# Two large attentions: the negated row maximum added by VectorE in the score bank, in seven of nine key chunks

**Profile.** The page is one execution under the profiler, slowest core; times in us unless marked ns, Lnnn a source line. Parts: engine busy times, 40 slices in busy tenths (PEclk is TensorE's granted clock), DMA queues, the critical chain, the costliest instruction groups (busy, mean ns, idle before and its releaser), DMA issues.

```text
span 3145.4 us, 39085 instructions
## 1 busy us (share of the span) xinstructions
PE 2424.8 (77%) x14606; PEld 1716.9 (55%) x14606; DVE 1796.7 (57%) x2915; ACT 1056.5 (34%) x1638; POOL 1536.9 (49%) x912
## 2 busy tenths in 40 slices
PE   1674899696899999457737658996969999994575
PEld 1662555486555555247537435546855555553464
DVE  5477555556455555646645665545555555556465
ACT  1122344121344444323512223431223444443334
POOL 2432678321487887315034126872226778781340
PEclk9987999798899999779857779997989999997787
DMA  3000000210000000000120010002100000000010
GB/s 95 24 1 12 26 2 3 81 41 7 21 3 13 11 3 3 11 10 14 37 82 2 1 31 7 3 3 81 41 14 14 9 6 11 3 3 10 11 36 29
DMA packets 100144, 63.77 MB, mean 20 GB/s; under 512 B 21086, under 2 KB 99192, under 8 KB 99704
## 3 DMA queue, kind: packets, MB, share of 16 engines
q1 hardware_dynamic: 99960, 61.34, 6.9%
HBM read 59.23 MB, written 2.10 MB: 19 GB/s over the span
## 4 chain that ended last, share of the span: by engine, by line
PE 67%; DVE 19%; ACT 5%; issue 3%; POOL 1%; POOLq 1%; DMA 1%; SPq 1%; DVEq 0%; ACTq 0%; PEldq 0%
PE PA L1399 13%; PE PA L1384 7%; PE PB L1384 6%; PE PTV L1349 4%; PE PA L207 4%; PE PTV L207 4%; PE PA L208 4%; PE PA L209 4%; PE PTV L208 4%; PE PTV L209 3%; PE PB L207 2%; DVE neg_max_parts L1766 2%; PE PB L209 2%; PE PB L208 2%; DVE stats L279 2%
## 5 line engine op out<-in xcount | busy, mean ns | idle before, releaser
L1227 POOL TENSOR_TENSOR p_sum<-p_sum,p 128x1024 f32<-128x1024 f32 x280 | 666.0, 2378 | 145.2 <-ACT p L1688 128.5
L1766 DVE TENSOR_REDUCE neg_max_parts<-PTV 128x2 f32<-128x1024 f32 x368 | 451.2, 1226 | 416.9 <-PE PTV L1349 416.8
L1399 PE MATMUL PA<-p,v 128*64 128x512 f32 (+1 forms) x1728 | 422.0, 603 | 6.3 <-ACT o_raw L1669 6.3
L1688 ACT ACTIVATE p<-PA 128x1024 f32<-128x1024 f32 x192 | 197.2, 1027 | 477.6 <-PE PA L1384 477.6
L408 PE MATMUL PA<-ident,XN 128*128 128x128 f32 x168 | 39.3, 424 | 255.9 <-DVE XN L354 255.9
L1399 PEld LDWEIGHTS PA<-p,v 128*64 128x64 f32 (+1 forms) x1728 | 107.2, 136 | 180.3 <-issue 132.1
L1349 PE MATMUL PTV<-k_hi,q_hi 64*128 64x512 f32 x736 | 171.5, 460 | 33.7 <-DVE neg_max_parts L1766 33.5
L1688 ACT ACTIVATE p<-PB 128x1024 f32<-128x1024 f32 x192 | 196.4, 1023 | 1.5 <-PE PB L1384 1.4
L408 PEld LDWEIGHTS PA<-ident,XN 128*128 128x128 f32 x168 | 33.9, 225 | 259.1 <-issue 134.7
L1784 DVE RECIPROCAL inv_sums<-PB 128x256 f32<-128x256 f32 x88 | 150.6, 1734 | 29.2 <-PE PB L1406 29.2
L1349 PEld LDWEIGHTS PTV<-k_hi,q_hi 64*128 64x128 f32 x736 | 70.9, 187 | 150.6 <-issue 95.1
(11 more groups left out here) (532 smaller groups left out, 7306.5 us busy)
## 6 DMA issues: line engine op xcount, KB each, us to landing
experts_raw<-in_L_ffn_w_dram SPq DMA_DIRECT2D x48, 256.0 KB, 4.2
experts_raw<-in_L_ffn_w_dram SPq DMA_DIRECT2D x12, 512.0 KB, 5.7
qk_raw<-in_L_xattn_Wq_dram SPq DMA_DIRECT2D x24, 128.0 KB, 2.3
X<-in_x_dram SPq DMA_DIRECT2D x2, 1024.0 KB, 8.0
prep_raw<-in_L_xattn_Wk_dram SPq DMA_DIRECT2D x16, 128.0 KB, 2.3
prep_raw<-in_L_xattn_Wv_dram SPq DMA_DIRECT2D x16, 128.0 KB, 2.4
prep_raw<-in_L_xattn_WqT_dram SPq DMA_DIRECT2D x16, 128.0 KB, 2.3
prep_raw<-in_L_xattn_Wo_dram SPq DMA_DIRECT2D x16, 128.0 KB, 2.5
```

The lines of the kernel that those rows point to most:

```text
L1227: pool.tensor_tensor(PS[g % 2][:], first, PR[s % R][:], ALU.add).then_inc(add_p, 1)
L1399: ins = pe.matmul(OB[ROWS[hd], :], V[n // 2 % 2][0:kk, c, (n % 2) * P + hd * DH:(n % 2) * P + (hd + 1) * DH], PR[s % R][0:kk, hd, :], star ...
L1688: act.activation(PR[s % R][:], src, ACT.Exp).then_inc(ex, 1)
L1766: dve.tensor_reduce(NMX[g % 2][:, i % 2, :, i // 2], both, AX.X, ALU.max, negate=True).then_inc(m_red, 1)
```

**Starting point.**

| what | before |
|---|---|
| time, median of 3 runs (lowest, highest) | 3146.76 us (3143.05, 3146.83) |
| the profiled execution: its time, its span | 3147.14 us, 3145.4 us |
| busy in the span: TensorE, VectorE, ScalarE, GpSimd | 77%, 57%, 34%, 49% |
| matmuls of the scores, line 1384, by product and bank | 432 each |
| exponents of 128 x 1024, line 1688 | 192 from PA, 192 from PB |
| chain that ended last: TensorE, VectorE, ScalarE | 67%, 19%, 5% |

**Reference program.**

```python
q1 = split_heads(x1 @ Wq1, N1)            # 1024 queries, 64 columns a head
k = jnp.concatenate([k1, k2], axis=1)     # 1024 + 77 keys
v = jnp.concatenate([v1, v2], axis=1)
sim = jnp.einsum('bihd,bjhd->bhij', q1, k) * scale
attn = jax.nn.softmax(sim, axis=-1)       # exp(sim - max over the keys) / sum
out = jnp.einsum('bhij,bjhd->bihd', attn, v)
return out.reshape(B, N1, h * d) @ Wo + bo
```

**Modification.** In chunks 1 to 7 of each half the fourth product is gone. In its place VectorE adds a tile `MB` to the score bank, in place, before the exponent reads it. `MB` (128 x 1024) holds the negated maximum of each query on all partitions. It is made once for each half by `max_spread` (ones times `MR` into PTV) and a copy by ScalarE; TensorE waits for that copy before its next product into PTV. Chunks 0 and 8 keep the fourth product.

```diff
+            SUBS = (1, 2, 3, 4, 5, 6, 7)
+            def subs_to(s):
+                return len(SUBS) * (s // KC) + sum(c <= s % KC for c in SUBS)
...
+            def max_spread(pe, g, done):
+                pe.wait_ge(mr, g + 1)
+                pe.wait_ge(m_red, done)
+                for hd in range(2):
+                    ins = pe.matmul(PTV[:, hd * HALF:(hd + 1) * HALF], ones_r[ROWS[hd], :], MR[g % 2][ROWS[hd], :],
+                                    start=True, stop=True)
+                ins.then_inc(mb_ps, 1)
...
-                for lhs, rhs, at in ((KH[q], QH[q], cols), (KH[q], QL[q], cols), (KL[q], QH[q], cols),
-                                     (None, MR[h], slice(0, HALF))):
+                products = [(KH[q], QH[q], cols), (KH[q], QL[q], cols), (KL[q], QH[q], cols)]
+                if c not in SUBS:
+                    products.append((None, MR[h], slice(0, HALF)))
+                for p_, (lhs, rhs, at) in enumerate(products):
...
                     values(pe, s + 6)
                     values(pe, s + 7)
+                    max_spread(pe, g + 1, max_done(n, 4, 1))
+                    pe.wait_ge(mb, g + 2)
                     max_group(pe, n, 4, 2)
...
                     values(pe, s + 15)
+                    if build:
+                        max_spread(pe, g + 2, max_done(n, 8, 1))
+                        pe.wait_ge(mb, g + 3)
                     max_group(pe, n, 8, 2)
...
+            def spread_copy(act, g):
+                act.wait_ge(mb_ps, g + 1)
+                if g:
+                    act.wait_ge(subbed, len(SUBS) * g)
+                act.activation(MB[:].rearrange("p h q -> p (h q)"), PTV[:, :], ACT.Copy).then_inc(mb, 1)
...
-                act.wait_ge(s_ps, s + 1)
+                if c in SUBS:
+                    act.wait_ge(subbed, subs_to(s))
+                else:
+                    act.wait_ge(s_ps, s + 1)
...
+            def subtract(dve, s):
+                g, c = s // KC, s % KC
+                if c not in SUBS:
+                    return
+                kk = CHUNKS[c][1] - CHUNKS[c][0]
+                dve.wait_ge(s_ps, s + 1)
+                dve.wait_ge(mb, g + 1)
+                dve.tensor_tensor(SP_[s % 2][0:kk, :], SP_[s % 2][0:kk, :], MB[0:kk].rearrange("p h q -> p (h q)"),
+                                  ALU.add).then_inc(subbed, 1)
...
                     max_parts(dve, n, 2, 0)
+                    subtract(dve, s + 4)
+                    subtract(dve, s + 5)
                     max_parts(dve, n, 2, 1)
                     if n:
                         invert(dve, g - 1, 0)
                         invert(dve, g - 1, 1)
                     if build:
                         q_lo(dve, n + 1, 0, PT)
                         q_lo(dve, n + 1, 1, PV)
+                    subtract(dve, s + 6)
+                    subtract(dve, s + 7)
                     max_parts(dve, n, 3, 1)
                     max_all(dve, g + 1)
```

More of the change, by code:

```diff
@@ L1099, in latent_attention @@
                 MR = [sb(f"max_rows{k}_{h}", [P, HALF], F32R) for h in range(2)]
+                MB = sb(f"max_spread{k}", [P, 2, HALF])
                 NMX = [sb(f"neg_max_parts{k}_{h}", [P, 3, 2, QT]) for h in range(2)]
@@ L1132, in latent_attention @@
             s_ps, ex = signal(st + "_scores"), signal(st + "_exp")
+            mb_ps, mb = signal(st + "_max_spread_ready"), signal(st + "_max_spread")
+            subbed = signal(st + "_max_subtracted")
             pv_ps, o_sb = signal(st + "_pv"), signal(st + "_out_copied")
@@ L1385, in scores @@
                                         ones_r[ROWS[hd], 0:z - a] if lhs is None else lhs[ROWS[hd], a:z],
-                                        rhs[ROWS[hd], at], start=rhs is QH[q] and lhs is KH[q], stop=lhs is None)
+                                        rhs[ROWS[hd], at], start=p_ == 0, stop=p_ == len(products) - 1)
                 ins.then_inc(s_ps, 1)
@@ L1478, in _ @@
                     max_scores(pe, 1, i)
+                max_spread(pe, 0, MG + AHEAD)
                 pe.wait_ge(v_sb, 5)
@@ L1485, in _ @@
                     vbuild = vg < groups
+                    if n == 0:
+                        pe.wait_ge(mb, 1)
                     max_group(pe, n, 0, 0)
@@ L1704, in _ @@
                 rows_copy(act, 0)
+                spread_copy(act, 0)
                 act.wait_ge(masks_set, 3 if mask else 1)
@@ L1732, in _ @@
                             rows_copy(act, g + 1)
+                        if j == 4:
+                            spread_copy(act, g + 1)
                         if j == 5:
@@ L1740, in _ @@
                             rows_copy(act, g + 2)
+                            spread_copy(act, g + 2)
                 for i in range(2):
@@ L1820, in _ @@
                 for n in range(pairs):
-                    g = 2 * n
+                    g, s = 2 * n, 18 * n
                     build = n + 1 < pairs
                     max_parts(dve, n, 0, 0)
+                    subtract(dve, s + 0)
+                    subtract(dve, s + 1)
                     max_parts(dve, n, 0, 1)
@@ L1830, in _ @@
                         k_lo(dve, n + 1, 1, PV)
+                    subtract(dve, s + 2)
+                    subtract(dve, s + 3)
                     max_parts(dve, n, 1, 1)
@@ L1848, in _ @@
                     max_parts(dve, n, 4, 0)
+                    subtract(dve, s + 8)
+                    subtract(dve, s + 9)
                     max_parts(dve, n, 4, 1)
@@ L1856, in _ @@
                     max_parts(dve, n, 5, 0)
+                    subtract(dve, s + 10)
+                    subtract(dve, s + 11)
                     max_parts(dve, n, 5, 1)
                     max_parts(dve, n, 6, 0)
+                    subtract(dve, s + 12)
+                    subtract(dve, s + 13)
                     max_parts(dve, n, 6, 1)
@@ L1863, in _ @@
                     invert(dve, g, 1)
+                    subtract(dve, s + 14)
+                    subtract(dve, s + 15)
                     max_parts(dve, n, 7, 1)
@@ L1868, in _ @@
                     max_parts(dve, n, 8, 0)
+                    subtract(dve, s + 16)
+                    subtract(dve, s + 17)
                     max_parts(dve, n, 8, 1)
```

**After the run.** Change in run time: +6.6%.

The changed kernel takes 3349.94 us (median of 4 runs, 3342.19 to 3360.87) against 3144.91 us before (median of 4, one run more than in the table above). The ratio is 1.0656, with a 95% interval of 1.0624 to 1.0688: slower by 205 us, and beyond the forecast's range.

A forecast was written before the change was run, and what follows sets the result against it. The prediction took TensorE to set the pace, busy for 197 of 200 us. Its terms, -78 us for products, +77 us for spreads and +96 us for additions, summed to +95 us: 3242 us, range 3165 to 3320 us.

The forecast's parts named there:

- The saving: On TensorE, one product gone in 7 chunks of each of 48 halves: 336 at 0.23 us, about 78 us shed.
- The spreads: On TensorE, 48 spreads, each a matmul pair plus waiting for ScalarE's copy: 1.5 to 1.7 us a half, 72 to 82 us.
- The additions: In VectorE's queue, 336 additions of 128 x 1024 make TensorE wait: 2 to 7 us a pair, likeliest 4, about 96 us.
- The path named: Additions stand ahead of maximum parts that free PTV; where reciprocals coincide, TensorE waits for PTV, low parts of Q or maxima.
- The way to the other side: VectorE's idle time takes all additions, half of each copy wait is hidden: about 3110 us; chance of faster 0.07.

**Why the prediction was wrong.**

Slower was forecast and slower it is, but by 205 us and not by 95 us. The time of 3350 us lies outside the range of 3165 to 3320 us. The forecast was a sum: 78 us saved on TensorE, 77 us lost at the spreads, 96 us lost by the additions. Each of the three terms was sized too kindly, and the clock was left out. The saving (39 us) and the spreads (103 us) fell outside what was given for them; the additions (127 to 147 us) stayed inside their 48 to 168 us.

**The main cause.** VectorE's 336 additions of 1.22 us each, put between the scores and their exponents in a queue that also frees PTV. With the additions cut from 1024 to 64 columns the kernel took 3202.56 us, 147 us less. With the additions but with only the first spread of each attention it took 3233.07 us, 127 us more than the same kernel without additions. The second cause is the 48 spreads, with their wait for ScalarE's copy: added alone to the kernel before, they cost 103 us. Against both stands a saving of only 39 us. The sum -39 + 103 + 127 is 191 us of the 205 us measured. It counts the four first spreads of the attentions twice, some 9 us by estimate, so that about 20 us show only with both causes together.

**The saving, "336 products at 0.23 us, about 78 us": mis-sized by half.** With the product dropped, no additions and four spreads left, the kernel took 3105.99 us, 39 us less than the kernel before. Without these spreads it would be some 48 us, by estimate. That TensorE was busy for 197 of 200 us did not make each product worth its pitch. Two fewer products between two maximum parts let TensorE arrive before VectorE has done its 1.23 us reduction. It then waits, and the weight load that had run under the products shows too: 0.29 us won for 0.47 us removed in the step compared.

**The spreads, "1.5 to 1.7 us a half, 72 to 82 us": mis-sized.** With the spreads alone added the kernel took 3248.75 us, 2.15 us a half. The wait itself was right: from the spread's first product to the next into PTV it is 1.62 us in the changed kernel's timeline (2168.22 to 2169.84). What the sum left out is what standing still does to the clock, and in the changed kernel the wait for the maximum rows ahead of the spread. With the spreads alone the mean clock in the attentions is 0.96 over 1610 us, which is 64 us of full-clock time lost against 33 us before. Both are seen in the timeline of the changed kernel:

```profile
2653.97 0.49 PE L1386 MATMUL PTV<-max_rows,ones_rounded 64*128 64x512 f32 x2 [1.22 <-ACT max_rows L1693]
...
2654.51 1.02 ACT L1699 ACTIVATE max_spread<-PTV 128x1024 f32<-128x1024 f32 x1 [0.59 <-PE PTV L1386]
...
2655.58 0.50 PE L1360 MATMUL PTV<-k_hi,q_hi 64*128 64x512 f32 x2 [1.12 <-ACT max_spread L1699]
```

and in the windows over the same stretch and, first, over an earlier spread (third from the end, the granted clock):

```profile
2625.00:2630.00 5.00, 3.46 (x24) 2.42 (x24) 2.71 (x3) 1.02 (x1) 4.77 (x5) 1.00 0.00 0
...
2650.00:2655.00 5.00, 3.25 (x18) 1.09 (x14) 1.98 (x2) 3.52 (x5) 5.00 (x4) 1.00 0.00 0
2655.00:2660.00 5.00, 4.05 (x20) 3.06 (x22) 3.05 (x3) 0.59 (x2) 4.77 (x4) 0.68 0.00 0
```

TensorE stands for 1.22 us and for 1.12 us, and then the mean clock is 0.68, a mix of the 2.4 and the 1.2 GHz level. Not every wait has this behind it: at the spread before, TensorE stands for 1.12 us and the clock stays at 1.00 to 2655 us; at the spread after, it stands for 1.12 us and the clock is 0.93 and then 0.73 in the windows from 2690 and from 2695 us. With TensorE kept busy by useless products during the copies, the changed kernel took 3320.96 us, 29 us less. So the clock at the spreads is a cause by experiment; how much of the rest of the clock's fall belongs to which wait stays open.

The Trainium skill, "TensorE: Matmul & The Clock Gate", section "HAM oscillation — how this bites in real kernels", tells of a matmul loop that waits for DMA for 3 to 5 us in every turn and whose clock is throttled anew each time, and puts the cost at half the throttled time. The trace agrees in kind, clock 1.00 and then 0.68 behind the waits, but here the waits ahead of the fall were 1.22 and 1.12 us.

**The additions, "2 to 7 us a pair, likeliest 4, about 96 us": inside the range, but 31 to 51 us above the likeliest, and their path only in part right.** They measured 127 us with one spread an attention and 147 us in the full kernel, 5.3 to 6.1 us for each of 24 pairs of heads. Their length of 1.22 us was right. The Trainium skill, "VectorE: DVE Perf Modes", section "Why PSUM operands drop a tier", holds float32 with an operand in PSUM to the slowest rate; the trace agrees, with 1.22 us for 1024 elements a partition, as long as the reduction of that size.

The path named was that the additions stand ahead of the maximum parts that free PTV, and that TensorE waits for PTV, for the low parts of Q or for the maxima. TensorE's idle time in the four attentions grew by 156 us, out of 202 us in all. That bears out a part of this path: 40 us are for the parts and 20 us for the last reduction of the maxima (55 us are the waits for the spreads' copies). The wait for the low parts of Q did not grow (2.6 us, before and after). What the forecast did not name is ScalarE's queue: 42 us of the new idle time are for maximum rows, output copies and exponents. They stand there behind exponents that now wait for VectorE. With the additions moved behind the parts the kernel took 3530.5 us, 181 us more, and it was these waits that grew. So the place ahead of the parts is not what to mend. It is the length that costs: 17 us of new work a pair on an engine that now stands on both ways, to PTV and to the exponents.

**The way to the other side**, that VectorE's idle time takes in the additions, did not come about. VectorE is busy for 391 of 561 us in the last attention, so there is idle time left. More than half of it lies ahead of the maximum parts (281 us over the whole run), where VectorE waits for TensorE to write PTV.

**What to carry to other kernels.**

Where an engine is busy for 98% of the time, a product removed is worth its pitch only if the next wait for another engine doesn't come forward with it. Look at how long the reduction or copy that it used to cover still takes.

Work moved to an engine with idle time must be placed in that engine's queue before it is counted as free. Here the mean said that it fits (52 of 62 us a pair), and it cost 127 us without the repeated spreads and 147 us with them. Follow what stands behind it in the next engine's queue too.

A round trip to another engine and back costs the wait, 1.62 us here, plus what it brings with it: 2.15 us each alone, 2.66 us each beside the additions. A part of that is the clock.

**What the runs showed of the hardware.**

- A wait in front of a pair of products also exposes their weight load: the next work followed the pair after 0.43 us, against 0.33 us where the load ran under other products.
- Behind two waits of TensorE, of 1.22 and 1.12 us, the mean granted clock went from 1.00 to 0.68; behind one wait of 1.12 us it stayed at 1.00, behind another it went to 0.93 and 0.73. Useless products in such waits made the kernel 29 us faster.
- A VectorE addition in place in the score bank, 128 x 1024 with the second operand in SBUF, takes 1.22 us, the same as a reduction that reads that size and writes two columns.
